# Writing the constant rows of the stacked operands on VectorE instead of GpSimd

### Which function is being tuned?

```python
# layer 0, cross attention, masked: 16 heads of width 16
logits = jnp.einsum('bhqd,bhkd->bhqk', qh, kh) / jnp.sqrt(16.) + mask * -1e9
out = jnp.einsum('bhqk,bhkd->bhqd', jax.nn.softmax(logits, axis=-1), vh)
# layer 0, feed forward, begins with a latent attention: 16 heads of width 8
scores = jnp.einsum('bhsk,bhtk->bhst', Q[..., :8], K) / math.sqrt(8)
ao = jnp.einsum('bhst,bhtv->bhsv', jax.nn.softmax(scores, axis=-1), V)
# layer 2, cross attention, with rotary q and k: 16 heads of width 16
q, k = q * cos + rotate_half(q) * sin, k * cos + rotate_half(k) * sin
attn_w = jax.nn.softmax(jnp.einsum('bhqd,bhkd->bhqk', q, k) * 16 ** -0.5, axis=-1)
```

### Which lines change?

VectorE writes the constant rows, not GpSimd: buffer 0 right after its other constants at the start of the stage, buffers 1 and 2 after both prologues and the normalising of batch 2, ahead of the row maxima. Zero rows are written in the latent attention alone (`HD == 8`, `PADDED`); in the other two the turned scores read rows 0 to 98 only, where they read all 128 before.

```diff
-    M0 = 96
+    M0, PADDED = 96, HD == 8
+    TURNED = P if PADDED else M0 + 3
...
@@ gpsimd
-                def linked(ins):
-                    links[0] += 1
-                    ins.then_inc(S["stack_link"], 1)
-                    pool.wait_ge(S["stack_link"], links[0])
-
-                def set_stack(b):
-                    for stack in (qs, ks):
-                        if R < M0:
-                            linked(nc.gpsimd.memset(stack[b][32:64, :, :], 0.0))
-                            linked(nc.gpsimd.memset(stack[b][64:128, :, :], 0.0))
-                        else:
-                            linked(nc.gpsimd.memset(stack[b][M0:P, :, :], 0.0))
-                    nc.gpsimd.memset(ks[b][M0:M0 + 3, :, :], 1.0).then_inc(S["stack_set"], 1)
-                    pool.wait_ge(S["stack_set"], b + 1)
-                set_stack(0)
                 pool.wait_ge(S["setup"], 1)
                 for n in range(2):
                     rstds(n)
-                    pool.wait_ge(S["rstd"], n + 1)
-                    set_stack(n + 1)
                     split_ready("k", n)
...
@@ vector
                 ins.then_inc(S["setup"], 1)
+                links = [0]
+
+                def set_stack(b):
+                    if PADDED:
+                        for stack in (qs, ks):
+                            nc.vector.memset(stack[b][32:64, :, :], 0.0)
+                            ins = nc.vector.memset(stack[b][64:128, :, :], 0.0)
+                        links[0] += 1
+                        ins.then_inc(S["stack_link"], 1)
+                        dve.wait_ge(S["stack_link"], links[0])
+                    nc.vector.memset(ks[b][M0:M0 + 3, :, :], 1.0).then_inc(S["stack_set"], 1)
+                set_stack(0)
                 dve.wait_ge(S["weights"], 16 * len(fns["weights"]))
...
                 norm(2)
                 normed(2)
+                for b in (1, 2):
+                    set_stack(b)
                 for h in range(16):
                     row_max(h, batch(0, 0))
...
@@ tensor, turned scores
-                                              ks[buf][:, h, t * P:(t + 1) * P], qs[buf][:, h, :],
+                                              ks[buf][0:TURNED, h, t * P:(t + 1) * P], qs[buf][0:TURNED, h, :],
```

More of the change, by code:

```diff
@@ L2337, in body @@
                         add_bias(nc, keep, fns["bias"], c * QT, QT).then_inc(S["biased"], 1)
-                links = [0]
-                def linked(ins):
-                    links[0] += 1
-                    ins.then_inc(S["stack_link"], 1)
-                    pool.wait_ge(S["stack_link"], links[0])
-                def set_stack(b):
-                    for stack in (qs, ks):
-                        if R < M0:
-                            linked(nc.gpsimd.memset(stack[b][32:64, :, :], 0.0))
-                            linked(nc.gpsimd.memset(stack[b][64:128, :, :], 0.0))
-                        else:
-                            linked(nc.gpsimd.memset(stack[b][M0:P, :, :], 0.0))
-                    nc.gpsimd.memset(ks[b][M0:M0 + 3, :, :], 1.0).then_inc(S["stack_set"], 1)
-                    pool.wait_ge(S["stack_set"], b + 1)
-                set_stack(0)
                 pool.wait_ge(S["setup"], 1)
```

### What does the profiler show before the change?

One profiled execution on the slowest core, in us unless ns is written; L12 is line 12 of the kernel. 1 busy time (PEld: TensorE's weight loads), 2 busy tenths in 40 slices (PEclk: granted clock), 3 DMA queues, 4 the chain that ended last, 5 costly groups with the idle time before them and its releaser, 6 DMA issues. The chain is left out here.

```text
span 5696.4 us, 85095 instructions
## 1 busy us (share of the span) xinstructions
PE 4216.9 (74%) x24860; PEld 2912.5 (51%) x24861; DVE 2973.5 (52%) x8540; ACT 2062.2 (36%) x4644; POOL 1517.3 (27%) x1650
## 2 busy tenths in 40 slices
PE   4777388836946999997555827777979999995706
PEld 2554155514734777775435715554646666663305
DVE  4665367722443555555662246664216556555586
ACT  2667034311213555553111203333114444442371
POOL 5554423231031000001774533332100000000061
PEclk7999589868978999998777969998989999997958
DMA  4443322231125000000105943332000000001001
GB/s 108 88 84 66 94 52 49 47 114 64 64 75 185 5 6 6 4 4 23 55 5 150 250 116 76 76 75 53 0 26 5 6 4 6 6 0 46 0 0 59
DMA packets 216213, 306.33 MB, mean 54 GB/s; under 512 B 36983, under 2 KB 173007, under 8 KB 207794
## 3 DMA queue, kind: packets, MB, share of 16 engines
q1 hardware_dynamic: 177970, 258.19, 17.2%
q0 software_dynamic: 27648, 36.18, 2.6%
q10 hardware_dynamic: 10368, 9.44, 0.5%
HBM read 192.44 MB, written 140.12 MB: 58 GB/s over the span
## 5 line engine op out<-in xcount | busy, mean ns | idle before, releaser
L481 DVE TENSOR_REDUCE L1nmax<-L1score 128x2 f32<-128x512 f32 x256 | 174.7, 683 | 237.7 <-PE L1score L376 237.7
L1746 POOL DMA_INDIRECT x_slots<-L1fh,L1fslot_of x256 | 255.0, 996 | 79.4 <-issue 79.1
L1047 DVE TENSOR_REDUCE L3nmax<-L3score 128x1 f32<-128x512 f32 x256 | 173.9, 680 | 163.8 <-PE L3score L373 163.8
L314 ACT COPY L3pT<-L3ptp 128x512 f32<-128x512 f32 x256 | 150.1, 586 | 281.2 <-PE L3ptp L389 281.0
L1632 PE MATMUL L3fb<-L3fdownT,x 128*128 128x256 f32 x384 | 87.6, 389 | 215.6 <-DVE x L1600 215.2
L1055 ACT ACTIVATE L1prob<-L1score,L1nmax 128x256 f32<-128x256 f32 x512 | 239.3, 478 | 13.0 <-DVE L1nmax L481 8.4
L155 POOL TENSOR_TENSOR L3rstd<-L3mv,eps 128x2 f32<-128x2 f32 x48 | 9.4, 195 | 843.7 <-DVE L3mv L188 843.7
L2407 DVE CUSTOM_DVE_ANT_0 L0masked<-L0score,L0maskrows 128x256 f32<-128x256 f32 x512 | 192.4, 420 | 68.2 <-issue 65.5
L155 POOL TENSOR_TENSOR L1rstd<-L1mv,eps 128x2 f32<-128x2 f32 x32 | 6.2, 194 | 792.8 <-DVE L1mv L188 792.8
L2412 DVE TENSOR_REDUCE L0fnmax<-L0fscore 128x2 f32<-128x512 f32 x256 | 171.5, 684 | 87.8 <-PE L0fscore L2582 86.5
L2503 ACT ACTIVATE L0fprobT<-L0ftscore 128x512 f32<-128x512 f32 x256 | 147.4, 599 | 193.2 <-PE L0ftscore L2599 192.4
(11 more groups left out here) (516 smaller groups left out, 11635.7 us busy)
## 6 DMA issues: line engine op xcount, KB each, us to landing
L1fwgu<-in_L1fwgu SPq DMA_DIRECT2D x64, 384.0 KB, 3.6
L0ks<-k_parts SPq DMA_DIRECT2D x96, 128.0 KB
L1fwd<-in_L1fwd SPq DMA_DIRECT2D x64, 192.0 KB, 3.9
L2ks<-k_parts SPq DMA_DIRECT2D x96, 128.0 KB
x_slots<-L1empty SPq DMA_DIRECT2D x8, 1344.0 KB, 15.2
L1fxs<-x_slots SPq DMA_DIRECT2D x64, 168.0 KB, 4.3
m_slots<-L0fnothing SPq DMA_DIRECT2D x9, 1024.0 KB, 11.2
moe0rows<-m_slots SPq DMA_DIRECT2D x72, 128.0 KB, 2.0
```

Of the source, the lines that this page charges most:

```text
L314: nc.scalar.copy(pT[p][:, :, :].rearrange("p a b -> p (a b)"), ptp[:, :]).then_inc(S["pT_copied"], 1)
L481: return nc.vector.tensor_reduce(nmax[:, p, :], bank[:, :].rearrange("p (t k) -> p t k", t=QT), AX.X, ALU.max, negate=True)
L1047: return nc.vector.tensor_reduce(nmax[:, p, 0:1], bank[:, :], AX.X, ALU.max, negate=True)
L1746: nc.gpsimd.indirect_dma_start(dram["x_slots"], bass.IndirectOffsetOnAxis(slot_of[par][:, t, k:k + 1], 0), h[par][:, t, :], None, bounds_c ...
```

### How fast was the old version?

| | |
|---|---|
| median of 3 runs | 5709.54 us (5709.49 to 5710.92) |
| the profiled execution: its own time | 5698.16 us |
| its span | 5696.4 us |
| TensorE busy | 4216.9 us, 74% |
| VectorE busy | 2973.5 us, 52% |
| ScalarE busy | 2062.2 us, 36% |
| GpSimd busy | 1517.3 us, 27% |
| granted TensorE clock, mean | 0.873 of full speed |

### Did it help?

About level: a run takes 0.4% less time than it did.

| | before | after |
|---|---|---|
| median of 11 runs | 5709.49 us (5691.90 to 5723.10) | 5684.96 us (5672.45 to 5697.15) |
| the profiled execution: its own time | 5698.16 us | 5681.25 us |
| its span | 5696.4 us | 5679.4 us |
| GpSimd busy | 1517.3 us | 1402.0 us |
| VectorE busy | 2973.5 us | 2985.5 us |

The ratio is 0.996, with a 95% interval of 0.9947 to 0.9972: a saving of 16 to 30 us, 24.5 us by the medians.

The account below looks back on a forecast made before the run. Engines running serially in the heads of three attention stages were taken to set the time; savings of 8 (masked), 8.5 (latent) and 6 us (rope) sum to -22.5, so 5687 us; it took 5685 us, range 5664 to 5699.

Parts of the forecast that it names:

- a pair of normalising instructions: Two prologues of each attention stage: VectorE's pair takes 7.28 us during GpSimd's fills, not 0.73; about 6.5 us saved six times.
- the prediction's 7.5 us a prologue: Masked stage's two prologues: 6.5 us each, plus about 1 each as GpSimd's k split no longer waits for fills; 15 together.
- VectorE's own fills: Masked head, ahead of the first row maxima: two fills of 4096 elements at an estimated 3.5 us each, 7 us back.
- Masked stage: 8 forecast: Masked head: 15 us gained in two prologues, 7 us back for two VectorE fills, net -8 us.
- up to 5 more: Masked head: early statistics could free up to 5 us more if GpSimd's first operation starts sooner.
- Latent stage: 8.5 forecast: Latent head: two normalisings (-13) and earlier GpSimd work (-4) leave -13 at the third normalising; late fills make it net -8.5 us.
- the five fills ahead of VectorE's statistics: Start of the latent stage: VectorE does these itself, ending about 4 us later than GpSimd's first operation started before.
- 4 to 5 us of the ten late fills: Latent head after the third normalising: ten fills, 35 us, mostly hidden behind 21.44 us of m_slots and reloads; 4 to 5 stick out.
- -13 and +7: Rope head: both long normalisings go (-13 us), VectorE's fills come back (+7), net -6 us.
- Turned scores over 99 rows: Turned scores reading 99 rows rather than 128 should cost the same, as 96-row scores already take as long as 128-row ones.
- The rival of the prediction: VectorE fills take twice the estimate: latent loses 50 us, the other stages 1 each, about 5760 us; slower had chance 0.04.
- 15 against 14: Masked stage under the slower VectorE fill: prologues gain 15 us, fills take twice their estimated 7; a loss of 1 was claimed.

### Why was the prediction right, and where its terms were not?

The prediction said 5685 us, range 5664 to 5699, from a saving of about 8 us in the head of the masked stage, 8.5 in the latent's and 6 in the rope's (a head runs from a stage's first issue to its first turned score: two prologues, the third normalising, the first row maxima). Measured were 5684.96 us, 24.5 us less by the medians, and in the two profiled executions 11.7, 15.1 and 1.9 us, 28.7 together. The direction holds, and so does the cause, GpSimd's fills in the prologues. That the total met the forecast within 1 us is in part luck: two heads gave 3.7 and 6.6 us more than forecast, one 4.1 us less.

**The main cause: GpSimd no longer fills in the prologues.** Such a fill costs twice. It holds up VectorE's normalising, and it takes GpSimd's own time. The prediction named both, and counted mostly the first: a pair of normalising instructions takes 7.28 us instead of 0.73 while GpSimd fills, six times, 6.5 us each, 39 us. That hold is shown. In the changed kernel every pair in the heads takes 0.73 or 0.74 us. With GpSimd still writing but one fill instead of three beside the pair, it took 4.00 us: one instruction waits out the fill and the other runs free. With GpSimd's fills moved behind the prologues, the long pair moved with them, to 7.28 us in the third normalising, and the kernel still took 18.4 us less than before: what counts is where the fills stand, more than who writes them. The Trainium skill, page SBUF — State Buffer, section Who interferes with whom, says that VectorE's two-port modes and GpSimd share one pair of ports as an exclusive lock: whoever issues first has it for its whole instruction, and `tensor_scalar` can enter such modes. The trace agrees in size: the longest single normalising instruction is 3.68 us beside fills of 3.5. Which of the two was issued first can't be read from it, as the held pair's row starts 0.02 to 0.03 us ahead of the fill's.

**Where the hold was the last wait, and where it wasn't.** Only in the rope stage did the 6.5 us of a pair lie on the path alone: there GpSimd waited 11.3 us for the statistics ahead of each `rstd`, and the prologues got 6.8 and 6.6 us shorter. In the masked and latent stages of the kernel before, GpSimd's own queue ended last. Behind each `rstd` it did its fills (10.7 us, and 17.8 in the latent stage), then its splits, and came to the next `rstd` 0.5 and 2.3 us after the statistics were ready (masked), 1.9 and 2.6 us after them (latent); in the masked prologues it was busy for 21.1 of 21.9 us. By these rows, and that is an estimate, taking away VectorE's hold alone would have left those four prologues as long as they were. For the masked stage the prediction's 7.5 us a prologue, 6.5 of hold and 1 of GpSimd's, has the right size for another reason: GpSimd started to split k 10.8 us after the pair's start, and 3.3 and 1.6 us after it in the changed kernel, less a new wait of 1.0 us for q in the second: 7.5 and 8.2 us. No run takes away one of the two costs and leaves the other.

**What comes back: VectorE's own fills.** The prediction gave 3.5 us to a fill of 4096 elements, 7 for two. Two took 8.7 us, from the end of the normalising to the first row maximum. The term was mis-sized by how the row was read. A MEMSET row of VectorE says 3.47 us, but a gap of 0.80 to 0.91 us stands ahead of it that nothing else fills, about 4.3 us a fill. The rows before the change had it already: the fills of 32 and 736 elements repeat every 0.82 us, which is 1.07 ns an element and 4.4 us for 4096, where the duration of the longer row alone gives 0.91.

**Masked stage: 8 forecast, 11.7 measured.** The two prologues gave 7.5 and 8.2 us (7.5 each forecast). The fills took 8.7 instead of 7. The "up to 5 more" from GpSimd's first operation did come: that operation, and with it the first normalising, was 7.0 us earlier, 5.6 of it a wait of GpSimd after its input was ready. And 2.2 us were lost to a term that wasn't in the sum, the longer trip of the row maxima through memory, told at the rope stage. In the kernel with fewer fills, GpSimd also filled first and had no such wait; whether the kernel before has it in every execution was not tried, and so neither is how much of the 24.5 us it is.

**Latent stage: 8.5 forecast, 15.1 measured.** One cost, that of a fill of zeros, was mis-sized and spoiled two steps. First, the five fills ahead of VectorE's statistics were to end 4 us later than GpSimd's did; counted from the stage's start, the first normalising came 0.2 us earlier. The four zero fills were written as 2048 uint32 elements each, 1.76 us by the row, 2.2 with the gap, so a buffer costs about 13 us and not 17.5. The Trainium skill, page VectorE: DVE Perf Modes, section Zero memsets can be issued as uint32 (trn2), says that a VectorE memset of zero can be issued over 4-byte words, half the elements for bf16; the trace shows exactly that, while the ones stay at 4096. Second, 4 to 5 us of the ten late fills were to stick out from behind what the queue of stores and loads does meanwhile, 21.5 us of it on nine stores of zeros (`m_slots`). The cheaper fills (26.6 us for ten, not 35) hid wholly, with 3.3 us to spare between the split maxima and their store, so that 35 us would by these rows have stuck out by about 5, an estimate: the third normalising was 15.6 us earlier and the first store of maxima 15.6 us earlier too. That this cover is real shows when it is taken away: with the fills on VectorE inside the prologues the latent head took 116.6 us instead of 93.9.

**Rope stage: 6 forecast, 1.9 measured.** The forecast had -13 and +7. The first row maximum came 4.6 us earlier: -13.3 by the two prologues, and +8.7 for two fills, not 7. Another 2.7 us were lost behind it, a step the prediction lacked: the queue stores batch 1's k only once buffer 1 is filled, which is now behind both prologues, so the loads that follow, q's last, go out only 2.6 us ahead of the store of the row maxima (9.5 before). From that store to the first turned score it took 5.85 us instead of 3.12. With that fill written between the prologues it was 3.08 again, in the masked stage too (from 5.32). The cause of this loss is shown. That experiment didn't shorten the rope head, though (88.3 us): what the trip gave back, TensorE's prologues took. In the second one three projections ran at 3.78 us each, at the lower level of its clock (granted 0.50), where the changed kernel has 3.55, 3.61 and 1.99, and one in the first, ahead of the moved fill, took 3.78 instead of 1.99. Why the level differs wasn't settled.

**Turned scores over 99 rows: no cost and no gain, as forecast.** Median 273 ns a matmul with 128 rows and with 99, and for the 96-row scores too. What this part of the change does is drop two of three fills in two stages, and in these it does more than the whole change: alone, with GpSimd writing at the old places, it took 18.7 us off (ratio 0.9964, 0.9952 to 0.9975), and the masked and rope heads were together 4.3 us shorter than after the whole change. Moving the fills behind the prologues gains in the latent stage alone, whose head went from 109.3 to 93.9 us. In the totals the 18.7 and 24.5 us aren't clear of each other, as their intervals overlap. Which engine writes them there matters little: with GpSimd as the writer the kernel took 18.4 us less than before, with the whole change 24.5, and the intervals overlap.

**The rival of the prediction, a slower VectorE fill (5760 us), didn't come:** it would have needed twice the estimate of 3.5 us, and a fill took a quarter more at most. Its own sum gave the masked stage a loss of 1 us where its terms, 15 against 14, make a gain of 1.

### What carries over to other kernels?

Where an instruction takes a multiple of its usual time, look at what the other engines do in that moment: here it took ten times its time, and leaving one of three fills beside it gave half of that back before anything was moved. Then look at which wait ends last: a held instruction is worth its hold only where no other queue, here GpSimd's own, ends behind it. Drop constant writes that the reader can skip before moving them to another engine, and put what is left where another engine's queue is the longer one. Read the cost of a short repeated operation from start to start, not from its duration, and look at what its semaphore lets go: here a store that waited for a fill put its loads right ahead of the next trip through memory, and the trip took 2.2 to 2.7 us longer.

### What did the runs show of the hardware that was not expected?

- GpSimd's fill costs 3.5 us for 4096 bf16 elements whether it covers 3, 32 or 64 partitions, zeros too; VectorE's fill of zeros over the same bytes was issued as uint32 at 1.76 us by the row.
- A 12 KB store and reload of the row maxima had 1.41 us from the one issue to the other on a quiet queue, and 4.16 us with q's last three loads issued 2.6 us ahead of it. Over the masked and rope heads of all six traces it was 4.5 to 3.6 us with these loads issued 2.0 to 3.0 us ahead, and 1.4 us with 5.2 us or more.
- In one trace GpSimd's first operation of the program's first stage started 5.6 us after its input was ready, with nothing on the profile that it waited for; in the other five traces it started within 0.7 us. It stays open what that was.
- Three projections of eight matmuls in the rope head's second prologue took 3.78, 3.78 and 3.78 us in three of the kernels, about 3.6, 3.6 and 2.0 us in two and 3.3, 3.0 and 3.8 us in one, for the same instructions: about 2 us of a head that no edit touched directly.
